# A chain of small products over eight cores: weight-only work, copies and rounding steps take other places in each engine's order

## The chip, the cores and the metric

The kernel runs on all 8 cores of one Trainium2 chip. Each core takes one of eight sequences (256 tokens by 256 features); the weights are the same for all, and the cores don't talk to each other. The metric is device time in microseconds of the slowest core. A core has TensorE (matrix products into PSUM), VectorE, ScalarE and GpSimd for elementwise work, and DMA queues that SyncE and GpSimd issue to. Each engine runs its own instructions in order and waits on semaphores.

## The reference, cut to what matters

```python
x = x + attn_a(layernorm(x))   # 16 heads of 16, one K/V head, causal; then gelu MLP 256-1024-256, with biases and layer norms
x = x + ffn(layernorm(x))      # silu(x@gate)*(x@up) @ down, weights rounded to 8-bit floats, width 768
x = x + attn_b(layernorm(x))   # one head of 256, no mask
x = x + ffn(layernorm(x))      # the same weights again
```

All is float32. An accurate product is made of rounded parts: each float32 operand is split into a high part (rounded, type fp32r) and a low part (the rest), and three products (hi*hi, hi*lo, lo*hi) are summed.

## The kernel before, in words

The token axis is cut into two halves of 128 (half 0 and half 1), so most steps exist twice, as in `tr2.0` and `tr2.1`. `ORDER` is a list of steps written by hand, and every engine walks the same list and issues what it has to do in each step. So the order of the list is each engine's order; a step that an engine has no part in costs it nothing. `WARM` lists products of zeros that TensorE runs in the `warm` steps. `BANK` gives each step its PSUM bank, and a step waits until the last reader of what the bank held before is done.

The steps, in order: `bn`, `var`, `ln` are layer norm statistics, variance (its power of -0.5 is taken by GpSimd) and the normalised `hn`; `tr` transposes `hn` on TensorE, and ScalarE and VectorE make the high and low parts (`in_hi`, `in_lo`). `k`, `q`, `selk`, `selq`, `vp` make keys, queries and values, and `kst`, `qst` are copies in a stacked layout. `sm` makes scores, of which VectorE takes row maxima; `mt` transposes the maxima and puts them into `qst` (L581 on ScalarE, L776 on VectorE for `mt.2`); `st` makes shifted transposed scores, of which ScalarE takes exp, and GpSimd clears the masked ones of units 0 and 1. `pv` multiplies with the values, `raw` copies the result (L781, L609), `ta` transposes it, `nrm` divides by the sums, `ts` transposes and splits it (L554 on ScalarE, L760 on VectorE), `wo` is the output product with its residual (L813). `fc` and `proj` are the gelu MLP: for each of four blocks ScalarE takes gelu (L615) and the high part (L619), VectorE the low part (L835). `gu` and `down` are the FFN with six tiles (L629 silu, L844 the product of gate and up, L633 and L849 its parts); `sc3`, `res3` scale and add. `g`, `cq`, `vw`, `sb`, `pt`, `out` are the second attention; `gv`, `dv`, `sc5`, `res5` the second FFN.

Work on weights alone is spread between the steps:
- `tw`, `mqk`, `wvo` are products of the second attention's weights. `wvo.0.2` is a product with bias columns: four products of 256 columns and twenty of one column.
- `ACT_PREP`, `DVE_PREP`, `POOL_PREP` say after which step an engine does a piece of it. For `wo`, `wfc`, `wproj` (`SHIFTED_LO`) ScalarE writes the high part and the negated whole, and GpSimd then issues a DMA that adds the whole, which leaves the low part. For `gate`, `up`, `down` VectorE does steps `m` (binade), `g` (grid), `s` (difference) for each of two chunks, GpSimd adds the grid back by DMA (`b`), and VectorE finishes with `c`, which writes the 8-bit weight. TensorE's `need` waits for all chunks before a weight's first product.

Of the kernel before, what the change touches and what calls it, by code (L numbers as in the profile page):

```python
# [68 lines left out]
WARM = [(0, 10), (2, 4), (5, 3), (0, 3), (0, 3), (0, 1), (0, 5), (0, 3), (7, 11),  # L69
        (5, 1), (6, 1), (7, 11), (5, 1), (0, 3)]  # L70
# [11 lines left out]
        ("tw", 0): (0, 1), ("mqk", 0): 3, ("wvo", 0): (4, 4, 2), ("tr3", 0): 7, ("tr3", 1): 5, ("gu", 0): FFN_BANKS, ("down", 0): (4, 6),  # L82
# [3 lines left out]
BANK |= {("warm", n): b for n, (b, _) in enumerate(WARM)}  # L86
# [5 lines left out]
DVE_PREP = {"var1.1": ["wkv"], "sm.2": ["gate.m0", "gate.m1", "gate.g0"], "mt.2": ["gate.s0", "gate.g1", "gate.s1"],  # L92
# [4 lines left out]

SHIFTED_LO = {"wo": 1, "wfc": 2, "wproj": 2}
# [11 lines left out]
def build(nc, x, columns, rows, wq, wkv, wo, wfc, wproj, w_qk_t, w_v, w_out_t, gate_w, up_w, down_w, out):  # L110
    ctx = ExitStack()
    with ctx:  # L112
# [183 lines left out]
        sel_ok, kst_ok, qst_ok = sem("sel_ok"), sem("kst_ok"), sem("qst_ok")  # L296
# [15 lines left out]
        def last_read(step, i, r):  # L312
# [27 lines left out]
            if step == "selq":  # L340
                return qst_ok, r + 1
# [69 lines left out]
        def _(pool):  # L411
# [17 lines left out]
            def prepare(part):  # L429
                name, n = part[:-1], int(part[-1])  # L430
                if name in SHIFTED_LO:
# [3 lines left out]
                    pool.dma_start(chunk(w[name][1], n, of), chunk(raw[name], n, of), accum_op=ALU.add)\  # L435
                        .then_inc(ready[name], 16)
# [67 lines left out]
        def _(act):  # L504
            def prepare(part):

                name, n = part[:-1], int(part[-1])
                act.wait_ge(loaded[name], 16)
                whole, hi = (chunk(t, n, CHUNKS.get(name, 1)) for t in (raw[name], w[name][0]))
                act.activation(hi, whole, ACT.Copy).then_inc(w_hi_ok[name], 1)  # L510
                if name in SHIFTED_LO:

                    act.activation(chunk(w[name][1], n, CHUNKS.get(name, 1)), whole, ACT.Copy, scale=-1.0)\
                        .then_inc(w_neg_ok[name], 1)
# [9 lines left out]
            for (step, i), parts in ITEMS:  # L524
# [46 lines left out]
                if step == "selq":  # L571
                    for r in parts or range(4):
# [15 lines left out]
                if key == ("nrm", 1):  # L588

                    for r in range(2):  # L590
                        act.wait_ge(*done(("tw", 0), r))
# [9 lines left out]
                if key == ("tr3", 1):  # L601

                    act.wait_ge(*done(("wvo", 0), 2))
                    act.activation(shift[:, :], bank("wvo", 0, 2)[:, H:H + 2 * KT + 1], ACT.Copy).then_inc(shift_ok, 1)
                    act.activation(bvo, bank("wvo", 0, 2)[:, 0:H], ACT.Copy).then_inc(bvo_ok, 1)
# [37 lines left out]
        def _(dve):  # L643
# [8 lines left out]
            def prepare(part):  # L652
# [5 lines left out]
                name, stage, n = part[:-3], part[-2], int(part[-1])  # L658
                whole, g = chunk(raw[name], n), grid_chunk(name, n)
# [37 lines left out]
            for (step, i), parts in ITEMS:  # L697
# [25 lines left out]
                if step in AFFINE and i == 1:  # L723
# [44 lines left out]
                if step == "q":  # L768
                    for j in range(KT):
# [3 lines left out]
                                                 op0=ALU.add, op1=ALU.subtract).then_inc(q_lo_ok, 1)  # L773
                if step == "mt" and i == 2:
# [45 lines left out]
                if key == ("gu", 0):  # L820
# [73 lines left out]
        def _(pe):  # L894
# [41 lines left out]
            def need(*names):  # L936

                for n in names:
                    if n not in seen:
                        seen.add(n)  # L940
                        pe.wait_ge(ready[n], 16 * SHIFTED_LO[n] if n in SHIFTED_LO else CHUNKS.get(n, 1))

            for (step, i), parts in ITEMS:
# [201 lines left out]
                if step == "fc":  # L1145
                    need("wfc")
                    for c in range(FC_CHUNKS):
                        emptied(step, i, c)
                        both([features("wfc", P * (2 * c + j), bank(step, i, c)[:, S * j:S * j + S]) for j in range(2)],
                             "tr2", key)  # L1150
                if step == "proj":

                    need("wproj")

                    def whole(j, c):
                        pe.wait_ge(gelu_hi, c + 1)
# [39 lines left out]
                if step in ("down", "dv"):  # L1196
# [103 lines left out]
```

## Time and profile before

| | us |
|---|---|
| median of 3 runs | 104.14 |
| lowest and highest run | 102.72, 104.59 |
| the profiled execution | 102.5 |
| its span, slowest core (core 1) | 100.8 |
| spans of the cores | 98.0 to 100.8 |
| busy on core 1: TensorE, VectorE, ScalarE, GpSimd | 88.3, 72.6, 58.2, 31.9 |

The span goes from a core's first to its last instruction. TensorE's busy time is modelled and its products overlap, so a busy TensorE is not TensorE at its peak. "Granted clock" is the share of full speed that TensorE got: 1.00 is 2.4 GHz and 0.50 is 1.2 GHz.

### The profile page before, as it was taken

What the parts mean: (1) busy time and instruction counts of PE and PEld (TensorE: products, weight loads), DVE (VectorE), ACT (ScalarE), POOL (GpSimd) and SP (SyncE); (2) the same over time, 40 slices, a digit from 0 to 9 for tenths busy, and PEclk for the clock granted to TensorE, in tenths of its full rate; (3) what the DMA queues carried; (4) which work ended last, traced back from release to release, by engine and by line L of the source; (5) the groups of instructions that cost most, each with busy time, mean ns of one, the idle gap of its engine ahead of it and who ended that gap; (6) DMA issues with size and microseconds to landing.
All of it is one profiled execution on the core that took longest, in us unless ns stands there. A gap on an engine that the chain in (4) does not pass through costs nothing. (4 is left out here: it accounts for less than half of the span.)

```text
span 100.8 us, 1735 instructions; the slowest of 8 cores (98.0 to 100.8 us)
## 1 busy us (share of the span) xinstructions
PE 88.3 (88%) x574; PEld 67.7 (67%) x574; DVE 72.6 (72%) x186; ACT 58.2 (58%) x123; POOL 31.9 (32%) x55
## 2 busy tenths in 40 slices
PE   5929998998699698999599999999989989999960
PEld 2215886765235466789499597999728957489950
DVE  5577537999998568499997854388674788738861
ACT  5245395789798999849960012468513357148700
POOL 6349820427662466156310250000043400400000
PEclk9995899999999999999999998599999999999998
DMA  4699999999849699953992008000000000000003
GB/s 65 136 304 235 318 334 272 349 302 262 254 89 184 133 200 204 211 98 76 196 191 56 0 10 156 0 0 0 0 0 0 7 0 0 3 0 0 7 0 104
DMA packets 6729, 11.98 MB, mean 119 GB/s; under 512 B 832, under 2 KB 4160, under 8 KB 6720
## 3 DMA queue, kind: packets, MB, share of 16 engines
q0 software_dynamic: 1584, 4.72, 24.4%
q1 hardware_dynamic: 5136, 7.15, 23.8%
q8 instruction: 5, 0.08, 0.3%
q14 instruction: 4, 0.03, 0.1%
HBM read 6.88 MB, written 0.26 MB: 71 GB/s over the span
## 5 line engine op out<-in xcount | busy, mean ns | idle before, releaser
L950 PE MATMUL bank<-zeros_b 128*128 128x512 bf16 x60 | 17.7, 427 | 2.1 <-DVE zeros_b L680 1.1
L455 POOL TENSOR_TENSOR rstd<-veps,neg_half 128x1 f32<-128x1 f32 x10 | 6.0, 617 | 30.1 <-DVE veps L716 30.1
L950 PEld LDWEIGHTS bank<-zeros_b 128*128 128x128 bf16 x60 | 6.0, 106 | 8.4 <-issue 2.6
L554 ACT ACTIVATE in_hi<-bank 128x256 fp32r<-128x256 f32 x6 | 2.3, 384 | 15.5 <-PE bank L972 15.5
L844 DVE SCALAR_TENSOR_TENSOR wfc_raw<-bank,columns,wproj_raw 128x256 f32<-128x256 f32 x12 | 5.8, 483 | 4.5 <-ACT wproj_raw L629 2.8
L629 ACT ACTIVATE wproj_raw<-bank,columns 128x256 f32<-128x256 f32 x12 | 5.7, 475 | 5.2 <-PE bank L897 4.9
L796 DVE TENSOR_REDUCE m<-bank 128x2 f32<-128x512 f32 (+1 forms) x12 | 7.5, 683 | 1.1 <-PE bank L1034 1.0
L586 ACT ACTIVATE probs<-bank 128x512 f32<-128x512 f32 x12 | 6.5, 599 | 1.1 <-PE bank L1060 0.9
L1060 PE MATMUL bank<-qst,kst 128*128 128x512 f32 x12 | 4.7, 459 | 1.4 <-DVE qst L776 1.0
L972 PE MATMUL bank<-ident,hn 128*128 128x128 f32 x16 | 3.4, 297 | 2.9 <-DVE hn L721 2.9
L496 POOL TENSOR_SCALAR_AFFINE_SELECT probs<-probs 128x512 f32<-128x512 f32 x6 | 4.4, 752 | 3.9 <-ACT probs L586 3.9
L972 PEld LDWEIGHTS bank<-ident,hn 128*128 128x128 f32 x16 | 1.7, 146 | 5.8 <-DVE hn L721 3.4
L897 PE MATMUL bank<-in_hi,gate_8bit 128*128 128x256 f32 x24 | 5.4, 309 | 0.0
L897 PE MATMUL bank<-in_lo,gate_8bit 128*128 128x256 f32 x24 | 5.4, 310 | 0.0
L897 PE MATMUL bank<-down_8bit,mid_hi 128*128 128x256 f32 x24 | 5.3, 280 | 0.0
L633 ACT ACTIVATE mid_hi<-wfc_raw 128x256 fp32r<-128x256 f32 x12 | 4.9, 411 | 0.6 <-DVE wfc_raw L844 0.6
L897 PE MATMUL bank<-down_8bit,qst 128*128 128x256 f32 x24 | 5.2, 279 | 0.0
L897 PE MATMUL bank<-wproj_hi,mid_hi 128*128 128x256 f32 x16 | 4.1, 286 | 1.2 <-DMA wproj_lo<-wproj_raw 1.2
L849 DVE TENSOR_TENSOR qst<-wfc_raw,mid_hi 128x256 fp32r<-128x256 f32 x12 | 5.0, 417 | 0.3 <-ACT mid_hi L633 0.3
L897 PE MATMUL bank<-in_lo,up_8bit 128*128 128x256 f32 x24 | 5.2, 302 | 0.0
L623 ACT ACT_TABLE_LOAD x4 | 5.1, 1283 | 0.1
L897 PE MATMUL bank<-in_hi,up_8bit 128*128 128x256 f32 x24 | 5.1, 298 | 0.0
(220 smaller groups left out, 267.3 us busy)
## 6 DMA issues: line engine op xcount, KB each, us to landing
wfc_raw<-in_wfc SPq DMA_DIRECT2D x1, 1024.0 KB, 12.6
wproj_raw<-in_wproj SPq DMA_DIRECT2D x1, 1024.0 KB, 15.9
wfc_lo<-wfc_raw POOLq DMA_DIRECT2D x2, 512.0 KB, 4.8
wproj_lo<-wproj_raw POOLq DMA_DIRECT2D x2, 512.0 KB, 5.6
gate_raw<-in_gate_w SPq DMA_DIRECT2D x1, 768.0 KB, 9.0
up_raw<-in_up_w SPq DMA_DIRECT2D x1, 768.0 KB, 13.9
down_raw<-in_down_w SPq DMA_DIRECT2D x1, 768.0 KB, 17.2
gate_raw<-grid POOLq DMA_DIRECT2D x2, 384.0 KB, 4.4
```

The lines of the kernel that those rows point to most:

```text
L455: pool.tensor_tensor(rstd[:, i, c:c + 1], veps[:, i, c:c + 1], neg_half[:, :], ALU.pow)\
L586: act.activation(probs[i][:, r, :], bank(step, i, r)[:, :], ACT.Exp, scale=HD ** -0.5)\
L623: act.activation(scratch[:, :], ident[:, 0:1], NEXT_TABLE[key])
L629: act.activation(silu[:, S * t:S * t + S], bank(step, i, 2 * t)[:, 0:S], ACT.Silu, scale=col["gate_scale"][:, t:t + 1]).then_inc(silu_ok, 1)
L633: act.activation(mid_hi[:, t - 1, :], full[:, S * t - S:S * t], ACT.Copy).then_inc(fuse_hi, 1)
L796: dve.reduce_max(dst, src, axis=AX_X).then_inc(max_ok[i], 1)
L844: dve.scalar_tensor_tensor(out=full[:, f], in0=bank(step, i, 2 * t + 1)[:, 0:S], scalar=col["up_scale"][:, t:t + 1], in1=silu[:, f], op0=A ...
L849: dve.tensor_tensor(mid_lo[:, t - 1, :], full[:, S * t - S:S * t], mid_hi[:, t - 1, :].bitcast(F32), ALU.subtract).then_inc(fuse_lo, 1)
L897: ins = pe.matmul(o, sta, mov, start=(first and n == 0), stop=(last and n == len(products) - 1))
L950: pe.matmul(bank(step, i)[:, :], zeros_b[:, :], zeros_b[:, :].unsqueeze(1).broadcast_to([P, 4, P]), start=True, stop=True)
L972: ins = pe.transpose(bank(step, i)[:, P * k:P * k + P], src[:, P * k:P * k + P], ident[:, :])
L1060: ins = pe.matmul(b[:, :], keys, qst[:, 4 * g:4 * g + 4, tokens(min(i, 1))], start=True, stop=not masked)
```

## The change

Steps and pieces of weight work take other places in the list:
- The six steps `m`, `g`, `s` of gate all come after `mt.2` on VectorE (three stood ahead of it). `st.2` is cut in two around `pv.0`.
- `nrm.0 ts.0 nrm.1 ts.1` instead of `nrm.0 nrm.1 ts.0 ts.1`. ScalarE rounds `wfc2` and `wfc3` after `ts.1`.
- `tw` and half of `wvo` come after `wo`, `mqk` after `proj`, `wvo.0.2` after `down`; warm-up products are fewer (`warm.8` and `warm.10` are gone).
- The low part of `wproj` is no longer made by a DMA: ScalarE rounds chunks 0 and 1, VectorE chunks 2 and 3 (`h`), and VectorE subtracts (`l`). `proj` waits for it chunk by chunk.
- `wfc` is prepared by column blocks, so `fc` starts with the first half landed and waits for the second at block 2.
- One copy to `qst` and the copy `v_t` go from ScalarE to VectorE; `mqk_lo` goes from `tr2` to `tr3`.
- `down.c1` goes from after tile 2 to after tile 5 of `gu`. In `down` and `dv` half 0 is finished first.

```diff
@@ ORDER @@
-    sm.0.01 selq.0.3 sm.0.23 sm.1 mt.0 sm.2.01 st.0.01 sm.2.2 st.0.2 mt.1 sm.2.3 st.0.3 st.1.01 mt.2 st.1.23 st.2
-    pv.0 raw.0 pv.1 pv.2 ta.0 raw.1 ta.1 tw.0 warm.2 nrm.0 nrm.1 ts.0 ts.1 warm.3
-    wo.0 bn2.0 wo.1 var2.0 bn2.1 var2.1 ln2.0 ln2.1 mqk.0 warm.4 tr2.0 wvo.0.0 tr2.1 wvo.0.1 warm.5
-    fc.0 proj.0 warm.6 res2.0 bn3.0 var3.0 res2.1 bn3.1 ln3.0 var3.1 ln3.1 tr3.0 wvo.0.2 tr3.1 warm.7
-    gu.0 down.0 sc3.0 res3.0 sc3.1 bn4.0 res3.1 var4.0 bn4.1 var4.1 ln4.0 ln4.1 warm.8 tr4.0 warm.9 tr4.1 cq.0
-    g.0 cq.1 vw.0 sb.0 sb.1 vw.1 warm.10 pt.0 pt.1 out.0 bn5.0 out.1 var5.0 bn5.1 var5.1 ln5.0 ln5.1 warm.11 tr5.0 warm.12
+    sm.0.01 selq.0.3 sm.0.23 sm.1 mt.0 sm.2.01 st.0.01 sm.2.2 st.0.2 mt.1 sm.2.3 st.0.3 st.1.01 mt.2 st.1.23
+    st.2.01 pv.0 st.2.23 raw.0 pv.1 pv.2 ta.0 raw.1 ta.1 nrm.0 ts.0 nrm.1 ts.1
+    wo.0 bn2.0 wo.1 tw.0 wvo.0.0 var2.0 bn2.1 var2.1 ln2.0 ln2.1 warm.2 tr2.0 warm.3 tr2.1 wvo.0.1 warm.4
+    fc.0 proj.0 warm.5 mqk.0 res2.0 bn3.0 var3.0 res2.1 bn3.1 ln3.0 var3.1 ln3.1 tr3.0 warm.6 tr3.1 warm.7
+    gu.0 down.0 sc3.0 res3.0 bn4.0 sc3.1 res3.1 var4.0 bn4.1 var4.1 ln4.0 ln4.1 wvo.0.2 tr4.0 warm.9 tr4.1 vw.0
+    g.0 cq.0 cq.1 sb.0 sb.1 vw.1 pt.0 pt.1 out.0 bn5.0 out.1 var5.0 bn5.1 var5.1 ln5.0 ln5.1 warm.11 tr5.0 warm.12
...
-WARM = [(0, 10), (2, 4), (5, 3), (0, 3), (0, 3), (0, 1), (0, 5), (0, 3), (7, 11),
-        (5, 1), (6, 1), (7, 11), (5, 1), (0, 3)]
+WARM = {0: (0, 10), 1: (2, 4), 2: (2, 2), 3: (2, 1), 4: (3, 1), 5: (0, 1), 6: (0, 2), 7: (0, 3), 9: (5, 1),
+        11: (7, 11), 12: (5, 1), 13: (0, 3)}
...
-ACT_PREP = {"start": ["wkv0", "wq0"], "sm.1": ["wo0", "wfc0"], "raw.1": ["wfc1", "wfc2", "wfc3"],
-            "ts.1": ["wproj0", "wproj1", "wproj2", "wproj3"]}
+ACT_PREP = {"start": ["wkv0", "wq0"], "sm.1": ["wo0", "wfc0"], "raw.1": ["wfc1"], "ts.1": ["wfc2", "wfc3"], "tw.0": ["wproj0", "wproj1"]}
-DVE_PREP = {"var1.1": ["wkv"], "sm.2": ["gate.m0", "gate.m1", "gate.g0"], "mt.2": ["gate.s0", "gate.g1", "gate.s1"],
+DVE_PREP = {"var1.1": ["wkv"], "mt.2": ["gate.m0", "gate.g0", "gate.s0", "gate.m1", "gate.g1", "gate.s1"],
             "raw.0": ["up.m0", "up.g0"], "nrm.1": ["up.s0"], "ts.1": ["gate.c0", "gate.c1"],
-            "tr2.1": ["up.m1", "up.g1", "up.s1", "up.c0", "down.m0", "down.g0", "down.s0"],
-            "fc.0": ["up.c1", "down.m1", "down.g1"], "ln3.0": ["down.s1"], "tr3.1": ["down.c0"],
-            "gu.0.2": ["down.c1"]}
+            "ln2.1": ["up.m1"], "tr2.1": ["wproj.l0", "wproj.l1"], "fc.0.0": ["wproj.h2", "wproj.h3", "wproj.l2"],
+            "fc.0.1": ["wproj.l3", "up.g1"], "fc.0.2": ["up.s1"],
+            "fc.0": ["down.m0", "down.g0", "down.s0", "up.c0", "down.m1"], "var3.0": ["down.g1"],
+            "ln3.1": ["up.c1"], "tr3.1": ["down.s1"], "gu.0.2": ["down.c0"],
+            "gu.0.5": ["down.c1"]}
-SHIFTED_LO = {"wo": 1, "wfc": 2, "wproj": 2}
+SHIFTED_LO = {"wo": 1, "wfc": 2}
-             "pv.1": ["gate.b1"], "raw.1": ["wfc0", "wfc1", "up.b0", "wproj0"],
-             "fc.0": ["wproj1", "up.b1", "down.b0"], "ln3.1": ["down.b1"]}
+             "raw.0": ["gate.b1"], "raw.1": ["wfc0", "up.b0", "wfc1"], "fc.0": ["up.b1", "down.b0"], "ln3.1": ["down.b1"]}
...
+                if name == "wproj":
+                    whole, hi, lo = (chunk(t, n, CHUNKS[name]) for t in (raw[name], *w[name]))
+                    if stage == "h":
+                        dve.wait_ge(loaded[name], 16)
+                        dve.tensor_copy(hi, whole).then_inc(wproj_hi_dve, 1)
+                    else:
+                        dve.wait_ge(*((w_hi_ok[name], n + 1) if n < 2 else (wproj_hi_dve, n - 1)))
+                        dve.tensor_tensor(lo, whole, hi.bitcast(F32), ALU.subtract).then_inc(ready[name], 1)
+                    return
...
-                    for t in range(MT_FF - 2):
-                        for j in range(HALVES):
-                            product(j, t, mid_hi, fuse_hi)
+                    for j in range(HALVES):
+                        for t in range(MT_FF + 1):
+                            if t < MT_FF and (j == 0 or t > 1):
+                                product(j, t, mid_hi, fuse_hi)
                             if t > 0:
-                                product(j, t - 1, mid_lo, fuse_lo)
...
+                                ins = product(j, t - 1, mid_lo, fuse_lo)
+                            if j == 0 and t in (4, 5):
+                                product(1, t - 4, mid_hi, fuse_hi)
```

## Rows read from the trace of the kernel before

**Rows 1.** Spans and mean granted clocks of the cores, cores 1 and 3.
```profile
core 1: 100.8 us, clock 0.961
...
core 3: 98.9 us, clock 1.000
```

**Rows 2.** Timeline of core 3, VectorE: start, duration, line, operation, [idle before <-releaser].
```profile
25.43 0.70 DVE L776 TENSOR_SCALAR qst<-bank 32x512 fp32r<-32x512 f32 x1
...
27.11 0.98 DVE L670 TENSOR_SCALAR grid<-grid 128x768 f32<-128x768 f32 x1
...
29.12 0.69 DVE L781 COPY att_raw<-bank 128x512 f32<-128x512 f32 x1
...
37.35 0.42 DVE L813 TENSOR_TENSOR wo_raw<-bank,base 128x256 f32<-128x256 f32 x1
...
39.83 0.93 DVE L721 TENSOR_SCALAR hn<-wo_raw,mv,rstd 128x256 f32<-128x256 f32 x2 [0.26 <-POOL rstd L455]
```

**Rows 3.** Timeline of core 3, GpSimd, the two selects beside VectorE's grid steps.
```profile
25.75 1.94 POOL L496 TENSOR_SCALAR_AFFINE_SELECT probs<-probs 128x512 f32<-128x512 f32 x2 [1.23 <-ACT probs L586]
```

**Rows 4.** Timeline of core 3, ScalarE, the split of the attention output.
```profile
35.33 0.66 ACT L554 ACTIVATE ao_hi<-bank 128x256 fp32r<-128x256 f32 x2
```

**Rows 5.** Timeline of core 3, TensorE, from the maxima to proj.
```profile
24.21 0.60 PE L1043 MATMUL bank<-ident,m 128*128 128x128 f32 x4
...
35.86 0.36 PE L897 MATMUL bank<-wo_hi,ao_hi 128*128 128x256 f32 x1
...
40.57 1.03 PE L897 MATMUL bank<-wout_raw,wvb_raw 128*128 128x256 f32 x4
41.44 0.38 PE L967 MATMUL bank<-ident,hn 128*128 128x128 f32 x2
...
42.78 0.36 PE L897 MATMUL bank<-in_hi,wfc_hi 128*128 128x256 f32 x1
...
49.94 0.35 PE L897 MATMUL bank<-wproj_hi,mid_hi 128*128 128x256 f32 x1 [1.24 <-DMA wproj_lo<-wproj_raw]
```

**Rows 6.** Timeline of core 3, VectorE and then TensorE, from fc's end to tr3.
```profile
49.75 2.49 DVE L835 TENSOR_TENSOR qst<-wfc_raw,mid_hi 128x512 fp32r<-128x512 f32 x4
...
54.24 0.42 DVE L813 TENSOR_TENSOR gate_raw<-bank,base 128x256 f32<-128x256 f32 x1 [0.46 <-PE bank L897]
...
57.01 0.95 DVE L674 TENSOR_TENSOR down_raw<-down_raw,grid 128x768 f32<-128x768 f32 x1
...
58.91 0.41 DVE L721 TENSOR_SCALAR hn<-gate_raw,mv,rstd 128x256 f32<-128x256 f32 x1 [0.66 <-POOL rstd L455]
...
57.42 1.03 PE L897 MATMUL bank<-wout_raw,columns 128*128 128x256 f32 x4
58.29 1.84 PE L897 MATMUL bank<-columns,wqk 128*128 128x1 f32 x16
...
60.44 0.42 PE L972 MATMUL bank<-ident,hn 128*128 128x128 f32 x2
```

**Rows 7.** Busy time by engine in stretches of gu, core 3 and core 1 (PEclk: granted clock).
```profile
62.00:66.00 4.00, 4.00 (x37) 4.00 (x36) 3.10 (x10) 2.88 (x8) 0.00 (x0) 1.00 0.02 3
...
62.40:65.80 3.40, 3.40 (x19) 3.40 (x18) 1.47 (x6) 1.26 (x3) 0.00 (x0) 0.52 0.02 3
```

**Rows 8.** Timeline of core 1, TensorE, the first fc product.
```profile
43.15 0.36 PE L897 MATMUL bank<-in_hi,wfc_hi 128*128 128x256 f32 x1
```

**Rows 9.** Timeline of core 3, VectorE and TensorE, gu and down, in order of time.
```profile
61.42 0.48 PE L897 MATMUL bank<-in_hi,gate_8bit 128*128 128x256 f32 x2
...
65.37 0.55 DVE L678 TENSOR_SCALAR down_8bit<-down_raw 128x768 fp32r<-128x768 f32 x1
...
67.17 0.51 PE L897 MATMUL bank<-down_8bit,mid_hi 128*128 128x256 f32 x3
...
67.48 0.48 DVE L844 SCALAR_TENSOR_TENSOR wfc_raw<-bank,columns,wproj_raw 128x256 f32<-128x256 f32 x1
...
69.59 0.42 DVE L856 TENSOR_TENSOR base<-bank,rows 128x256 f32<-128x256 f32 x1 [0.72 <-PE bank L897]
```

More of the change, by code:

```diff
@@ L80 @@
         ("pv", 0): 3, ("pv", 1): 7, ("pv", 2): 7, ("ta", 0): 3, ("ta", 1): 6, ("ts", 0): 5, ("ts", 1): 2,
[1 row of a table removed]
-        ("tw", 0): (0, 1), ("mqk", 0): 3, ("wvo", 0): (4, 4, 2), ("tr3", 0): 7, ("tr3", 1): 5, ("gu", 0): FFN_BANKS, ("down", 0): (4, 6),
[1 row of a table added]
+        ("tw", 0): (0, 1), ("mqk", 0): 4, ("wvo", 0): (6, 6, 1), ("tr3", 0): 7, ("tr3", 1): 5, ("gu", 0): FFN_BANKS, ("down", 0): (4, 6),
         ("tr4", 0): 7, ("tr4", 1): 5, ("g", 0): (2, 3), ("cq", 0): 6, ("cq", 1): 6, ("vw", 0): 0, ("vw", 1): 1,
@@ L372, in chunk, with part @@
             return flat(t)[:, width * n:width * n + width]
+        def part(name, t, n, of):
+            if name == "wfc":
+                return t[:, :, INTER // of * n:INTER // of * (n + 1)]
+            return chunk(t, n, of)
         def grid_chunk(name, n):
@@ L427, in _, with prepare @@
             pool.memset(flat(vaug), 1.0).then_inc(m_clear, 1)
-            def prepare(part):
-                name, n = part[:-1], int(part[-1])
+            def prepare(work):
+                name, n = work[:-1], int(work[-1])
                 if name in SHIFTED_LO:
@@ L434, in prepare @@
                     pool.wait_ge(w_neg_ok[name], CHUNKS.get(name, 1) // of * (n + 1))
-                    pool.dma_start(chunk(w[name][1], n, of), chunk(raw[name], n, of), accum_op=ALU.add)\
-                        .then_inc(ready[name], 16)
+                    pool.dma_start(part(name, w[name][1], n, of), part(name, raw[name], n, of), accum_op=ALU.add)\
+                        .then_inc(lo_landed[name][n], 16)
                 elif name in shapes:
@@ L571, in _ @@
                 if step == "selq":
-                    for r in parts or range(4):
+                    for r in [r for r in parts if r > 0]:
                         act.wait_ge(*done(key, r))
@@ L587, in _ @@
                             .then_inc(exped[i], 1)
-                if key == ("nrm", 1):
+                if step == "tw":
                     for r in range(2):
-                        act.wait_ge(*done(("tw", 0), r))
+                        act.wait_ge(*done(key, r))
                         act.activation(chunk(wqk, r), bank("tw", 0, r)[:, :], ACT.Copy).then_inc(wqk_ok, 1)
@@ L600, in _ @@
                     act.activation(flat(wvo_hi), bank(step, i)[:, :], ACT.Copy).then_inc(wvo_hi_ok, 1)
-                if key == ("tr3", 1):
+                if step == "wvo" and parts == [2]:
                     act.wait_ge(*done(("wvo", 0), 2))
                     act.activation(shift[:, :], bank("wvo", 0, 2)[:, H:H + 2 * KT + 1], ACT.Copy).then_inc(shift_ok, 1)
+                if key == ("vw", 0):
                     act.activation(bvo, bank("wvo", 0, 2)[:, 0:H], ACT.Copy).then_inc(bvo_ok, 1)
@@ L773, in _ @@
                                                  op0=ALU.add, op1=ALU.subtract).then_inc(q_lo_ok, 1)
+                    dve.tensor_scalar(v_t[VT, :], bank("k", 0)[VT, 0:S], col["bkv"][VT, :], None, ALU.add)\
+                        .then_inc(vt_ok, 1)
+                if key == ("selq", 0) and 0 in parts:
+                    dve.wait_ge(*done(key, 0))
+                    dve.tensor_copy(qst[0:STACK, 0:2, :], blocks(bank(step, i, 0)[0:STACK, :], 2)).then_inc(qst_first, 1)
                 if step == "mt" and i == 2:
@@ L819, in _ @@
                         .then_inc(wvo_ok, 1)
-                if key == ("gu", 0):
+                if key == ("tr3", 1):
+                    dve.wait_ge(mqk_hi_ok, 1)
+                    dve.tensor_tensor(flat(w["mqk"][1]), bank("mqk", 0)[:, :], flat(w["mqk"][0]).bitcast(F32),
+                                      ALU.subtract).then_inc(mqk_ok, 1)
+                if key == ("vw", 0):
                     dve.wait_ge(shift_ok, 1)
@@ L1151, in _ @@
                 if step == "proj":
-                    need("wproj")
                     def whole(j, c):
+                        pe.wait_ge(ready["wproj"], c + 1)
                         pe.wait_ge(gelu_hi, c + 1)
```

54 lines of the change are left out of this document (30 added, 24 removed), and 2 rows, old and new, of the table BANK.

## The prediction, made before the changed kernel was run

> **What bounds the kernel now.** I read the spans of the cores first. The slowest core (1) takes 100.8 us, core 3, with a granted clock of 1.000, takes 98.9 [rows 1]. So there are two clocks to keep apart. Core 3 shows what the program costs by itself, and all times below are its times; core 1 shows what a fall of TensorE's clock adds. Then I read the timeline engine by engine. No single engine is the bound: the end is set by a relay in which the in-order queue of VectorE is late in one place, ScalarE's in another, a DMA in a third.
>
> Attention: VectorE's statistics for the last score group (L776) start at 25.43, though its transposes on TensorE started at 24.21 and took 0.60, so were done by 24.8: grid steps for the gate weights stand ahead of it [rows 2, 5]. Later ScalarE is the late one: the split of the attention output (L554) runs at 35.33, behind roundings of wfc and copies of wqk, and the first wo product follows at 35.86 [rows 4, 5].
>
> Stage fc to gu: the second transpose pair of tr2 starts at 41.44, behind four weight products (from 40.57, 1.03), though the two hn it needs are finished at 39.83 + 0.93 = 40.76 [rows 2, 5]. The first fc product starts at 42.78, and the first proj product waits 1.24 for wproj_lo's DMA [rows 5]. After proj VectorE adds the residual at 54.24, then runs 0.95 of grid work (L674) ahead of the second half's variance, and the second hn comes at 58.91 after waiting for GpSimd [rows 6]. TensorE is by then inside 16 one-column products (1.84) and takes the last transposes at 60.44 only, 1.1 after that hn is ready [rows 6]. gu starts at 61.42 [rows 9].
>
> The clock: in 62.4 to 65.8 core 1 was granted 0.52, near the 1.2 GHz level; core 3 had 1.00 (2.4 GHz) in the same stage [rows 7]. Core 1 had just come through the same one-column products. Core 1 ended 1.9 later than core 3 [rows 1]; 0.4 of it is there already when fc starts, at 43.15 against 42.78 [rows 5, 8], so the fall costs about 1.5.
>
> **The change, part by part.**
>
> *Statistics first.* L776 goes at 24.85 instead of 25.43, 0.6 earlier. But VectorE now idles from about 23.5 to 24.85, and all six grid steps of gate stand between L776 and the copy L781, where three stood. Four single-source steps at 0.55 and two differences at 0.95 (L674) are 4.1; two of the four fall beside GpSimd's two selects, where such a step took 0.98 [rows 2, 3, 6, 9], so I take 4.8, between 4.1 and 5.8 (all four slow). L781 moves from 29.12 to 25.55 + 4.8 = 30.35, 1.2 later. Splitting st.2 around pv.0 ends the pv work about 0.8 earlier, and nobody can use it while L781 is late. The Trainium skill (SBUF — State Buffer, "Who interferes with whom") has VectorE's two-port steps and GpSimd exclude each other for a whole instruction. Here both lengthen (0.55 to 0.98; a select averages 0.97), which agrees in kind; by a full lock-out up to 0.3 more would fall on L781, inside the bound above.
>
> *ScalarE's roundings behind the splits.* With only wfc1 after raw.1, ScalarE is free at about 32.1, so ts.0 is split when it comes. The chain is now VectorE's: L781 ends 31.05, two up steps 1.1, normalisation 0.8 (32.95), transposes 0.45, split 0.38, its low part 0.4 (34.2), and only behind that the second normalisation (35.0), since the order now reads nrm.0 ts.0 nrm.1. TensorE begins wo near 35.4 instead of 35.86. VectorE has still to do up.s0 (0.95), a low part (0.4) and two gate roundings (1.0) before the residual: 37.3 against 37.35 [rows 2]. So this whole part gives about 0; bounds 0.7 better (4.1) and 1.0 worse (5.8).
>
> *tw, wvo and mqk elsewhere.* tw (1.0) and half of wvo (0.9) fill TensorE between wo and tr2, while VectorE is in the layer norm: hidden. tr2.1 starts at about 40.75 instead of 41.44. Of these 0.7 the affine work of ScalarE (three in a row) eats 0.3: fc starts at 42.35, -0.4. The late roundings of wfc reach ScalarE's end by 37.9; GpSimd waits for them ahead of the variance of tr2, and is needed there at 38.7: hidden with 0.3 to spare (issue included). Their DMA has some 5 us to land before the third fc block at about 45.4: hidden; uncovered it would cost what it is late. wfc by column blocks doubles the runs per partition and halves their length; no row prices that, and 2 us of cover lie over it.
>
> *wproj_lo from a DMA to VectorE.* The 1.24 wait goes. VectorE takes on six operations of 0.35 to 0.62. Its queue from the first gelu low part (fc start + 3.2) is: 4 gelu low parts and 2 wproj low parts at 0.62 (four in 2.49, L835 [rows 6]), two copies at 0.35, five single-source steps at 0.5 to 0.55, two differences at 0.95 less overlap: 8.8 in all, ending at 42.35 + 12.0 = 54.35. TensorE finishes proj near 53.9, 2 earlier than before, but the residual add waits for VectorE: 54.35 against 54.24. The gain of the removed wait is thus swallowed. It comes back behind it: no L674 (0.95) before the second variance, one grid step (0.55 to 0.98) before res2.1 instead, and no one-column products in front of tr3.1. Adding up: residual, statistics and variance 1.25, grid step 0.6, the second half's residual, statistics, ln3.0 and variance 1.65, GpSimd 0.55, hn 0.45 and hand-overs 0.1 give tr3.1 at 58.95 instead of 60.44, and gu at 59.95 instead of 61.42: -1.5 in total so far. mqk_lo and down.s1 stand between tr3.1 and gu's first VectorE step, 1.55 in a gap of about 1.3: at most 0.2, gone after one tile.
>
> *down.c1 moves from gu.0.2 to gu.0.5.* TensorE's down products wait for both chunks of down. c1 used to run at 65.37, down started at 67.17 with no wait [rows 9]. Now c1 stands behind the last L844 (67.48) and the low part after it (to 68.25), and takes 0.55: 68.8, so TensorE stands for 1.65. Half 0 is now done after 14 products instead of 19, so its scaling starts at 70.7 against 69.59 [rows 9]; half 1 needs all 24 and bn4.0 now stands ahead of sc3.1 (0.25). Sum at tr4.1: +1.4.
>
> *wvo.0.2 in place of warm.8.* It costs 3.0 (57.42 to 60.44) [rows 6] and takes the place of 11 warm-up products. It delays tr4.0 by 0.5, and tr4.1 not at all. vw.0 before g.0 with both cq's ahead of sb puts 0.25 in front of sb.0 and takes 0.15 away at VectorE's low part: +0.1. In dv, half 0 ends earlier, half 1 decides: 0, within 0.1.
>
> *Sum without the clock:* -0.4 - 1.1 + 1.4 + 0.1 = 0.0.
>
> *Clock.* In front of gu there are now eight real mqk products in place of the one-column ones, so the fall worth 1.5 should go. After down nothing but four real and twenty one-column products, transposes and one warm-up product run until vw.0: TensorE looks as it did before the fall of core 1. Nearest row: 0.52 for 3.4 [rows 7]. There 3.4 at half speed lose 1.7 of work; less what falls on waits, 0.85 to 1.5; I take 1.2. The attention stage also grows poor in products (from 31.9 to 35.4 four transposes); half speed there would mostly fall on wo, tw and wvo, which have 1.3 of slack: 0 to 0.75, I take 0. So 1.5 becomes 1.2: -0.3.
>
> The profiled execution took 102.5 around its span of 100.8; with -0.3 it becomes 102.2. The median of the runs is 104.14, 1.6 above that execution, with runs from 102.72 to 104.59; the same difference on the median gives 103.8.
>
> **Rivals.**
>
> A. The clock holds after down: then 1.5 goes and nothing comes, 104.14 - 1.5 = 102.6; with the attention stage at its good bound (0.7) 101.9. For it: core 3 had the same one-column products as core 1 and kept its clock [rows 6, 7]. Against: it needs all eight cores to keep it, and one-column products stood before core 1's fall too.
>
> B. The other side: the clock falls once more, around the new 1.65 wait ahead of down. Then down's 24 products, 2.8 long, go at half speed and end up to 1.7 later, beside the fall behind it: 103.8 + 1.7 = 105.5. For it: the new wait is longer than the one of 1.24 at proj [rows 5]; against: 1.65 is short beside the 3.0 without real products that core 1 went through [rows 6]. It decides from the point that the fall comes before half of down's products are issued; a later one is the fall that the forecast counts. With the grid steps at their bad bound (1.0), 106.5.
>
> C. ScalarE's late roundings: if its splits are 0.8 later than I have them, GpSimd waits for the last rounding with the layer norm's power queued behind it, and fc starts 0.8 late: 104.6.
>
> D. The whole is a wash because everything moved was hidden: 104.1. The 1.24 wait and the 1.1 at tr3.1 speak against it, but in time it can't be told from the forecast.
>
> **How the numbers follow.** Forecast (gain of 1.5 before gu, 1.4 given back at down, one fall moved) 0.42; A 0.2; B 0.18; C 0.1; D 0.1. The likeliest gives 103.8. 2% is 2.1 us, about what a measurement of this kernel can tell from no change: the bounds are 102.06 and 106.2. Faster: half of A, and 0.07 of the forecast and D from better bounds (the attention stage, a cheaper VectorE queue): 0.17. Slower: half of B, 0.06 of the others: 0.15. Same: 0.68. The range 101.6 to 106.0 takes in A to its good bound and B up to 0.5 below its worst.
>
> **What would show it.** Right: a TensorE wait of about 1.65 ahead of the first down product, released by VectorE; no wait on a wproj DMA; the first residual after proj at VectorE's convenience, TensorE done 0.5 earlier; gu start about 1.5 earlier than 61.42 on a core with full clock; L781 1.2 later; granted clock 1.00 in gu and near 0.5 on several cores behind down. Wrong: gu starting less than 0.8 earlier (VectorE's queue was mis-sized), no wait before down, low clock in gu again, or a wait of GpSimd on ScalarE before tr2.

## The result, and the profile of the changed kernel

| | before | after |
|---|---|---|
| median, us | 104.25 | 107.01 |
| lowest and highest run | 102.72, 104.59 | 106.72, 107.58 |
| profiled execution, slowest core | 102.5, core 1 | 107.58, core 1 |
| its span | 100.8 | 105.9 |

The ratio is 1.046, 95% interval 1.040 to 1.052: slower, and outside the range that I gave. The column before has four runs, one more than the median of 104.14 above.

Two edits that my list of the change leaves out matter below. VectorE's two operations on `z_parts` (two small columns that the `cq` products need) go from `gu` to behind `vw.0`. ScalarE's copies of what `wvo.0.2` makes go from `tr3.1` to behind `wvo.0.2` (`shift`) and behind `vw.0` (the other, `bvo`).

Spans and granted clocks of the cores, after ([rows 1] before):

```profile
core 1: 105.9 us, clock 0.902
...
core 5: 103.5 us, clock 0.961
```

No core keeps its clock now. I call a stretch near half the clock a fall. Core 5 has no fall until 75 and shows what the program costs by itself up to there. To compare kernels I count from VectorE's first reduction of scores ("zero" below: 15.39 on core 3 before, 15.76 on core 1 before; after, 16.32 on core 5 and 15.40 on core 1). Start of each step behind zero, from the timelines:

| | before, core 3 | before, core 1 | after, core 5 | after, core 1 |
|---|---|---|---|---|
| first wo product | 20.47 | 20.46 | 19.85 | 20.35 |
| first fc product | 27.39 | 27.39 | 27.37 | 28.45 |
| first gu product | 46.03 | 46.03 | 44.51 | 45.57 |
| first down product | 51.78 | 53.31 | 51.91 | 52.98 |
| tr4.0 | 57.52 | 59.04 | 57.85 | 58.90 |
| tr4.1 | 58.37 | 59.90 | 58.32 | 59.37 |
| first sb product | 62.02 | 63.55 | 64.73 | 66.94 |
| first res5 (half 0) | 80.06 | 81.57 | 83.40 | 86.63 |

Timeline of core 5 after, VectorE: the statistics copy, `raw.0`, the hn of tr2, the first residual after proj, the second hn of tr3, `down.c1`, the first scaling (answers [rows 2, 6, 9]):

```profile
25.78 0.70 DVE L796 TENSOR_SCALAR qst<-bank 32x512 fp32r<-32x512 f32 x1 [0.92 <-PE bank L1075]
...
31.36 0.69 DVE L801 COPY att_raw<-bank 128x512 f32<-128x512 f32 x1
...
41.03 0.93 DVE L741 TENSOR_SCALAR hn<-wo_raw,mv,rstd 128x256 f32<-128x256 f32 x2 [0.67 <-POOL rstd L462]
...
55.56 0.41 DVE L833 TENSOR_TENSOR gate_raw<-bank,base 128x256 f32<-128x256 f32 x1
...
59.35 0.41 DVE L741 TENSOR_SCALAR hn<-gate_raw,mv,rstd 128x256 f32<-128x256 f32 x1 [0.66 <-POOL rstd L462]
...
67.63 0.55 DVE L698 TENSOR_SCALAR down_8bit<-down_raw 128x768 fp32r<-128x768 f32 x1
...
70.19 0.42 DVE L883 TENSOR_TENSOR base<-bank,rows 128x256 f32<-128x256 f32 x1 [1.67 <-PE bank L924]
```

The same core, TensorE (answers [rows 5, 6, 9]):

```profile
43.69 0.36 PE L924 MATMUL bank<-in_hi,wfc_hi 128*128 128x256 f32 x1 [0.15 <-issue]
...
56.03 1.99 PE L924 MATMUL bank<-wqk 128*128 128x256 f32 x8 [0.50 <-DVE gate_raw L833]
...
59.82 0.44 PE L1002 MATMUL bank<-ident,hn 128*128 128x128 f32 x2 [0.48 <-DVE hn L741]
...
60.83 0.48 PE L924 MATMUL bank<-in_hi,gate_8bit 128*128 128x256 f32 x2
...
68.23 0.51 PE L924 MATMUL bank<-down_8bit,mid_hi 128*128 128x256 f32 x2 [1.48 <-DVE down_8bit L698]
...
72.02 1.84 PE L924 MATMUL bank<-columns,wqk 128*128 128x1 f32 x16
...
74.64 0.40 PE L1002 MATMUL bank<-ident,hn 128*128 128x128 f32 x2
...
80.61 0.35 PE L924 MATMUL bank<-z_parts,in_hi 128*128 128x2 f32 x2 [1.03 <-DVE cq L855]
```

Up to tr4.1 the program does what was forecast: gu 1.5 earlier, a wait of 1.48 ahead of down, tr4.1 where it was (58.32 against 58.37). Behind it stands something new: `cq.1` waits 1.03 for VectorE's read of `cq.0`. The same way before the change, core 3, from tr4.1 to the first sb product (77.41 - 73.76 = 3.65):

```profile
73.76 0.44 PE L972 MATMUL bank<-ident,hn 128*128 128x128 f32 x2 [0.20 <-DVE hn L721]
...
77.41 0.28 PE L897 MATMUL bank<-in_hi,mid_hi 128*128 128x256 f32 x1
```

And then the clock. Busy time by engine in stretches of core 1, after (the number behind POOL is the granted clock; [rows 7] before), and the clock line of the page in 40 slices:

```profile
34.00:41.00 7.00, 5.59 (x25) 5.47 (x26) 5.67 (x17) 3.87 (x9) 3.25 (x5) 0.52 0.85 156
41.00:61.00 20.00, 18.36 (x130) 15.48 (x128) 17.69 (x39) 11.48 (x24) 5.51 (x7) 1.00 0.34 63
61.00:75.00 14.00, 12.51 (x102) 12.00 (x101) 11.02 (x29) 6.85 (x16) 2.11 (x3) 0.99 0.15 29
75.00:88.70 13.70, 12.21 (x55) 11.17 (x54) 6.34 (x21) 4.80 (x13) 2.14 (x3) 0.51 0.01 2
...
PEclk9999999999999558999999999999655557999999
```

The fall in gu is gone. Two others took its place, both near the 1.2 GHz level: 7 us in the attention stage, on six of the cores at least in part (five of these reach fc 0.9 to 1.1 late, core 7 does not), and 13.7 behind down. On core 5 the second one is 75 to 78.5 and again 81.8 to 85. All eight cores have one there.

From the table, core 1 after against core 1 before: fc +1.06; fc to gu -1.52; gu to tr4.1 -0.07, which is +1.47 for the program (13.81 on core 5 against 12.34 on core 3 before) and -1.54 for the old fall in gu; tr4.1 to the first sb product +3.92; from there to res5 +1.67. The sum is 5.06 at the first res5. The last residual comes 5.44 later, because half 1's now follows half 0's by 1.17 and not by 0.79; and zero itself comes 0.36 earlier in the span, so that the spans differ by 5.1.

### The profile page after: what moved, and what is told of

It reads as the page before. It is cut to its first block, busy times and chain, and to the rows that moved or that the text cites. A ratio compares the mean times of both kernels' runs of the same rounds, so it can differ in the third digit from the quotient of the medians.

```text
span 105.9 us, 1706 instructions; the slowest of 8 cores (103.5 to 105.9 us)
## 1 busy us (share of the span) xinstructions
PE 91.2 (86%) x554; PEld 71.7 (68%) x554; DVE 76.2 (72%) x194; ACT 54.8 (52%) x115; POOL 31.6 (30%) x53
## 4 chain that ended last, share of the span: by engine, by line
PE 55%; DVE 24%; ACT 7%; issue 5%; DMA 3%; POOL 2%; POOLq 1%; SPq 0%; DVEq 0%
PE bank L924 39%; PE bank L1002 4%; PE bank L980 3%; DMA x_in<-in_x 3%; DVE qst L860 2%; DVE grid L690 2%; DVE gate_raw L694 2%; ACT probs L593 2%; DVE grid L685 2%; PE bank L1161 2%; POOL rstd L462 2%; DVE hn L741 1%; PE bank L1066 1%; PE bank L1063 1%; DVE bnst L725 1%
## 5 line engine op out<-in xcount | busy, mean ns | idle before, releaser
L980 PE MATMUL bank<-zeros_b 128*128 128x512 bf16 x40 | 13.6, 468 | 1.1 <-DVE zeros_b L700 1.1
L980 PEld LDWEIGHTS bank<-zeros_b 128*128 128x128 bf16 x40 | 4.4, 115 | 5.5 <-issue 2.7
L924 PEld LDWEIGHTS bank<-down_8bit,mid_hi 128*128 128x128 f32 x24 | 4.3, 188 | 1.9 <-DVE down_8bit L698 1.7
L924 PE MATMUL bank<-in_hi,gate_8bit 128*128 128x256 f32 x24 | 4.9, 286 | 0.0
L924 PE MATMUL bank<-in_lo,gate_8bit 128*128 128x256 f32 x24 | 4.8, 282 | 0.0
```

The costliest lines, as they stand in the source:

```text
L924: ins = pe.matmul(o, sta, mov, start=(first and n == 0), stop=(last and n == len(products) - 1))
L980: pe.matmul(bank(step, i)[:, :], zeros_b[:, :], zeros_b[:, :].unsqueeze(1).broadcast_to([P, 4, P]), start=True, stop=True)
```

## The experiments

Each was timed beside the kernel before on the same chip; the ratio is to that, with its 95% interval. The chips differ between groups of runs, so compare ratios, and not medians, across them.

### What stands behind down, and the attention's clock (e1 to e4)

**e1** puts `wvo.0.2` (with ScalarE's copies of its results) and the 11 products of zeros back to their places before:

```diff
- ... tr3.0 warm.6 tr3.1 ...  ln4.0 ln4.1 wvo.0.2 tr4.0
+ ... tr3.0 wvo.0.2 warm.6 tr3.1 ...  ln4.0 ln4.1 warm.8 tr4.0   (warm.8: 11 products)
```

> The changed kernel with one part undone: wvo.0.2 (four products of 256 columns and twenty of one column) stands between tr3.0 and tr3.1 again, with its copies on ScalarE at tr3.1, and the eleven warm-up products stand behind down. Theory C (the clock): the long stretch at the lower level behind down is what the change lost; it goes, the way from tr4.0 to the first sb product is 4.5 us as before the change instead of 6.9 to 7.8, and 3.4 to 4.6 us come back. The late tr3.1 comes back too (+1.1), and perhaps the fall in gu (+1.5): about 104.5 us, 104 to 106. Theory O (the new order vw, g, cq, cq makes the chain long by itself, with VectorE's z and cq work in it): tr4.0 to sb stays at 6.5 or more, and the time is 107 us or above.

Measured: 109.04, ratio 1.059 [1.051, 1.067], by ratio slower than the changed kernel (1.046). The long fall between tr4 and sb is gone, yet that way takes 6.45 to 6.47 on every core and not the 4.5 of theory C: theory O was right. With `wvo.0.2` at tr3 gu starts at 47.4 to 49.4 behind zero, against 44.5 to 45.6 in the changed kernel, and some cores still had the attention's fall. What is lost there is more than the clock gives back behind down.

**e2** adds products of zeros to the attention: 4 ahead of ta.0, 3 behind ta.1, 7 between ts.0 and nrm.1.

```diff
- raw.0 pv.1 pv.2 ta.0 raw.1 ta.1 nrm.0 ts.0 nrm.1 ts.1
+ raw.0 pv.1 pv.2 warm.14 ta.0 raw.1 ta.1 warm.15 nrm.0 ts.0 warm.16 nrm.1 ts.1
```

> The changed kernel with 14 more warm-up products where TensorE waits in the attention stage: 4 ahead of ta.0, 3 behind ta.1, 7 between ts.0 and ts.1. Theory C: the fall at 34 to 41 us, seen on six of eight cores of the changed kernel, is made by the few products there; it goes, and the cores that had it reach fc 1.0 us earlier relative to the first score reduction (27.4 instead of 28.4). 106.0 us. Theory Q (the way from wo to fc is long because of VectorE's and GpSimd's queues, and the low clock is hidden): fc stays at 28.4 and the time at 107.0.

Measured: 105.95, ratio 1.029 [1.018, 1.041]. Core 1 in the stretch of the first row above:

```profile
34.00:41.00 7.00, 5.49 (x36) 4.02 (x35) 5.97 (x18) 4.76 (x10) 3.55 (x4) 1.00 0.90 166
```

The clock is 1.00 there on all eight cores, and fc starts at 27.36 to 27.45. So the attention's fall was worth 1.06, and the extra products cost nothing. The fall behind down stays, but on cores 0, 2 and 7 it begins only at the first sb product. These three show what the changed program itself costs there, with `wvo.0.2` where the change puts it. Core 2, TensorE, then VectorE:

```profile
72.39 0.41 PE L1002 MATMUL bank<-ident,hn 128*128 128x128 f32 x2
...
77.09 0.35 PE L924 MATMUL bank<-z_parts,in_hi 128*128 128x2 f32 x2 [0.97 <-DVE cq L855]
...
77.53 0.37 PE L924 MATMUL bank<-in_hi,mid_hi 128*128 128x256 f32 x1
...
75.11 0.16 DVE L849 CAST z_parts<-shift 128x2 fp32r<-128x2 f32 x1
```

From tr4.1 to the first sb product it takes 77.53 - 72.39 = 5.14 at a granted clock of 1.00 (5.15 on cores 0 and 7), against 3.65 before.

**e3** has the edits of both.

> The changed kernel with both edits of the two runs before this one: wvo.0.2 between tr3.0 and tr3.1 with eleven warm-up products behind down, and 14 more in the attention stage. Theory C: with the clock held nearly everywhere what is left is the change without its clock, which I put at 0.0 against the kernel before, plus 1.1 for tr3.1: 103.5 to 105 us, and the two gains add up. Theories O and Q: 106 us or more.

Measured: 107.05, ratio 1.039 [1.029, 1.048], above what I expected. Three cores now hold a clock of 1.000 to the end, and so this run splits clock from order, with `wvo.0.2` at tr3. Core 1, TensorE, then VectorE, then GpSimd:

```profile
77.32 0.44 PE L1002 MATMUL bank<-ident,hn 128*128 128x128 f32 x2 [0.20 <-DVE hn L741]
78.32 0.36 PE L924 MATMUL bank<-wvo_hi,in_hi 128*128 128x256 f32 x1 [0.56 <-ACT in_hi L563]
...
81.41 0.38 PE L924 MATMUL bank<-z_parts,in_hi 128*128 128x2 f32 x2 [0.73 <-DVE z_parts L851]
...
82.48 0.35 PE L924 MATMUL bank<-z_parts,in_hi 128*128 128x2 f32 x2 [0.47 <-DVE cq L855]
...
82.92 0.37 PE L924 MATMUL bank<-in_hi,mid_hi 128*128 128x256 f32 x1
...
80.05 0.63 DVE L849 CAST z_parts<-shift 128x2 fp32r<-128x2 f32 x1
80.72 0.64 DVE L851 TENSOR_TENSOR z_parts<-shift,z_parts 128x2 fp32r<-128x2 f32 x1
81.28 0.86 DVE L761 SCALAR_TENSOR_TENSOR mid_hi<-bank,shift,mid_hi 128x256 fp32r<-128x256 f32 x2
...
79.92 1.42 POOL L496 TENSOR_TENSOR y<-gate_raw,probs 128x256 f32<-128x256 f32 x2
```

At full clock tr4.1 to the first sb product takes 82.92 - 77.32 = 5.60, against 3.65 before. Three waits make most of it: 0.56 ahead of vw.0, which `cq.0` used to fill; 0.73 for z_parts; 0.47 for the read of `cq.0`, since both cq products share bank 6 and now follow each other, and that read is queued behind the low parts of `g`. The wait for z_parts belongs to this place of `wvo.0.2`: GpSimd's additions run beside the two operations here. In the changed kernel and in e2 those additions start behind them, and both operations took 0.16 on all eight cores.

**e4** is the kernel before without `warm.8`.

```diff
- ln4.0 ln4.1 warm.8 tr4.0
+ ln4.0 ln4.1 tr4.0
```

> The kernel before the change with one edit: the eleven warm-up products behind down (warm.8) are left out. They compute nothing. Theory C: the granted clock falls behind down on most cores and the way from tr4.0 to the output products grows by 2 to 4 us: 106 to 108 us. Theory O: those products hold nothing up and hold nothing, 104.2 us as before or slightly less.

Measured: 105.60, ratio 1.026 [1.014, 1.038]. All eight cores fall behind tr4, tr4.0 to the first sb product takes 6.8 to 7.1 instead of 4.5, and only clock does it, as no order changed. Core 0, busy time in a stretch behind tr4:

```profile
76.50:80.00 3.50, 3.50 (x18) 3.50 (x18) 1.16 (x3) 0.95 (x2) 1.47 (x3) 0.50 0.00 0
```

### The order of the second attention (e5, e9)

```diff
- ... tr4.1 vw.0 g.0 cq.0 cq.1 sb.0      (z_parts at vw.0)
+ ... tr4.1 cq.0 g.0 cq.1 vw.0 sb.0      (e5 on e3, z_parts at gu; e9 on the changed kernel, z_parts at tr4)
```

> The changed kernel with both edits of e3_both (wvo.0.2 at tr3, warm.8 behind ln4.1, extra products of zeros in the attention), and on top of it the order of the kernel before in the second attention: cq.0 g.0 cq.1 vw.0, with the two z_parts copies at gu. Theory (the order itself costs 2.0 between tr4 and sb.0, at full clock: z_parts late behind vw.0's low part, and the two cq products in one bank): from tr4 to the first sb product 4.5 instead of 6.46 on a core with clock 1.00, and the median 2.0 below e3_both (107.05), 105.0. Rival (the order costs 0.1, as I had predicted, and the 2.0 is rather left from the clock or from wvo.0.2's place): 6.3 or more stays, and the median is within 0.5 of 107.05.

Measured: 106.35, ratio 1.019 [1.009, 1.029]. The profiled core 2:

```profile
76.14 0.44 PE L1002 MATMUL bank<-ident,hn 128*128 128x128 f32 x2 [0.20 <-DVE hn L741]
...
79.83 0.28 PE L924 MATMUL bank<-in_hi,mid_hi 128*128 128x256 f32 x1
```

3.69 instead of 5.60, on all eight cores alike (tr4.0 to sb: 4.5). The stretch says 1.9. The ratio fell from 1.039 to 1.019, about 2 us; the runs scatter by more than that (104.56 to 108.08), so the stretch is the better witness.

> The changed kernel as it is (wvo.0.2 behind down, no extra products), with one thing undone: cq.0 g.0 cq.1 vw.0 again, and the two z_parts copies at tr4. Theory (the order costs 2.0 at any clock, and the fall of the clock behind down is a matter of its own): 2.0 off the stretch from tr4 to the first sb product on every core, the fall of the clock still there on all eight, median 105.0 against 107.01. Rival (the two go together: the waits inside that order, 1.5 of them, are what keeps the clock down): the fall becomes shorter as well or goes, median 104.0 or less.

Measured: 105.67, ratio 1.036 [1.023, 1.050]. Core 0, on which the clock held behind down, TensorE:

```profile
73.54 0.41 PE L1002 MATMUL bank<-ident,hn 128*128 128x128 f32 x2
74.69 0.38 PE L924 MATMUL bank<-z_parts,in_hi 128*128 128x2 f32 x2 [0.74 <-DVE z_parts L851]
...
77.83 0.28 PE L924 MATMUL bank<-in_hi,mid_hi 128*128 128x256 f32 x1
```

That is 4.29 from tr4.1 to sb. Against e2's 5.14 the order is worth 0.85 at full clock, with `wvo.0.2` behind down. It is not the 1.9 that e3 and e5 show with it at tr3. The 0.64 over the 3.65 before comes with `wvo.0.2`'s new place: its results and so z_parts are late, and `cq.0` waits 0.74 for them. From tr4.0 to sb core 0 took 4.76; the six cores with a whole fall took 7.2 to 7.3. In the changed kernel it was 6.9 to 8.0, 8.04 on core 1. Behind sb the gain is larger: sb to res5 came back from 19.69 on core 1 to 18.0 on every core, since the fall now ends at sb. From tr4.1 to res5 the slowest core took 27.26 in the changed kernel and takes 24.87 here, 2.4 less, of which the order at full clock explains at most 0.85. The rival was half right: the fall stays on seven cores, but it is shorter.

### The wait ahead of down (e6, e10)

```diff
- "gu.0.2": ["down.c0"], "gu.0.5": ["down.c1"]
+ "gu.0.2": ["down.c0", "down.c1"]                (e6, on e3)
- "var3.0": ["down.g1"], ... "tr3.1": ["down.s1"]
+ "var3.0": ["down.g1"], "var3.1": ["down.s1"]    (e10, with e6's edit, on e5)
```

> e3_both with down.c1 back behind tile 2 of gu. Theory (down waits for that rounding, as predicted with 1.65, and what was given back there reaches the end): no wait of TensorE on VectorE ahead of the first down product, gu to down 5.9 instead of 7.4, half 1's scaling 1.4 earlier, median 105.65. Rival (hidden: behind down TensorE or VectorE is late by as much for another reason, such as half 1 needing all 24 products): the wait goes, but tr4.1 comes under 0.5 earlier, median 106.6 or more.

Measured: 107.59, ratio 1.043 [1.032, 1.054]. Core 3, VectorE:

```profile
68.16 0.56 DVE L697 TENSOR_SCALAR down_8bit<-down_raw 128x768 fp32r<-128x768 f32 x1 [1.04 <-DMA down_raw<-grid]
```

The first down product comes 1.2 earlier, but the first scaling does not move (56.57 behind zero in both): VectorE stands 1.04 for the DMA that adds down's second grid, with two tiles queued behind. The rival held, by a mechanism neither had named.

> e5_second_order with down.s1 behind var3.1 (in VectorE's wait for GpSimd there) instead of behind tr3.1, and down.c1 behind tile 2 of gu. e6 showed that down.c1 early alone gains nothing: VectorE then waits 1.04 for the DMA that adds down's second grid. Theory (what holds the start of down is the place of down.s1, which starts that DMA, and not the place of down.c1): tr3.1 0.3 later, no wait at the first down product and none on that DMA, and the first scaling 8.2 behind gu's start, as in the kernel before, instead of 9.4; with the 0.3 a net 0.9 off 106.35. Rival (the order of down's products, half 0 ahead, is what costs): the waits go but the scaling still comes 9.0 or more behind gu's start.

Measured: 104.68, ratio 1.018 [1.003, 1.033]. No wait at either place; the scaling starts 8.21 behind gu (9.35 in e6), and res5 at 81.2 behind zero against 82.3 in e5. What held down was the late `down.s1`, which starts that DMA.

### Other places for wvo.0.2 (e7, e8, e11, e12)

```diff
- fc.0 proj.0 warm.5 mqk.0 ... tr3.0 wvo.0.2 warm.6 tr3.1
+ fc.0 proj.0 warm.5 wvo.0.2 mqk.0 ... tr3.0 warm.6 tr3.1       (e7, on e3; e8 with the edits of e5 and e6 too)
+ fc.0 wvo.0.2 proj.0 warm.5 mqk.0 ... tr3.0 warm.6 tr3.1       (e11, on e10, with the next two lines)
- POOL_PREP "raw.1": ["wfc0", "up.b0", "wfc1"]
+ POOL_PREP "raw.1": ["wfc0", "up.b0"], "ln2.1": ["wfc1"]
- down.0 ... ln4.1 wvo.0.2 tr4.0
+ down.0 ... ln4.1 warm.8 wvo.0.2 tr4.0                         (e12: warm.8 is 4 products)
```

> e3_both with wvo.0.2 between proj and mqk instead of between tr3.0 and tr3.1. TensorE waits there for the layer norm, about 4.6 between the end of proj and tr3.0, of which mqk takes 2. Theory (the 24 products of wvo.0.2 cost 2.7 only because they stand on the path at tr3; in front of mqk they are free): gu starts 44.5 behind the first score reduction, as in the changed kernel, instead of 47.2, clock still near 1.0 behind down, median 104.3. Rival 1 (proj's last products and mqk are pushed so that mqk's copies delay tr3): gu at 46 or later. Rival 2 (the one-column products ahead of mqk bring the fall of the clock into gu on some cores, as in the kernel before): granted clock near 0.5 in gu, that core 1 to 1.5 later.

Measured: 107.15, ratio 1.041 [1.033, 1.049]. Both rivals: gu at 46.15 on the two cores with full clock in that stage (mqk ends late and ScalarE's copy of it stands ahead of the split of tr3), and 47.5 to 47.8 on the others, whose mqk products run at half clock right behind the twenty one-column ones. Core 0, TensorE (mqk took 1.99 above):

```profile
57.45 3.40 PE L924 MATMUL bank<-wqk 128*128 128x256 f32 x8
```

> The edits of e5, e6 and e7 together. If the three theories hold and their gains add up: 2.0 + 1.4 + 2.7 below e3_both = 101.0, and faster than the kernel before (102.65 in its last runs). If they overlap (for instance TensorE's wait at down is replaced by one on down's second chunk from its DMA, since gu starts 2.7 earlier): 102 to 103, the same as before.

Measured: 103.82, ratio 1.008 [1.003, 1.013]. Clean cores end at 80.9 behind zero, four others at 82.5 with the fall ahead of gu.

> e10 with two more edits: wvo.0.2 in front of proj, where TensorE is ahead of VectorE, instead of at tr3, and the issue of wfc's second DMA on GpSimd behind ln2.1 instead of in front of var2. Theory: fc starts 0.3 earlier (27.05 behind the first score reduction), proj's end comes 1.1 later instead of the 2.7 at tr3, and the one-column products have dense ones behind them, so the clock holds: gu near 45.6, end 79.2 behind the first score reduction on a clean core, against 80.06 in the kernel before; 102.0 or less. Rival (one-column products bring a fall wherever they stand): proj or the products behind it at half clock on some cores, 1.5 later, 103 to 104.

Measured: 105.26 against 103.52, by four runs too scattered (103.01 to 106.25) for an interval. fc starts at 26.81, 0.56 earlier; gu at 46.5 and not 45.6, as VectorE now waits 1.36 for proj. GpSimd beside the changed kernel's, first after (core 5), then e11 (core 3):

```profile
39.21 1.20 POOL L442 DMA_DIRECT2D wfc_lo<-wfc_raw  x1 [0.89 <-ACT wfc_lo L522]
39.95 1.57 POOL L462 TENSOR_TENSOR rstd<-veps,neg_half 128x1 f32<-128x1 f32 x2
```

```profile
37.88 0.56 POOL L461 TENSOR_TENSOR rstd<-veps,neg_half 128x1 f32<-128x1 f32 x1 [1.40 <-DVE veps L735]
38.60 0.69 POOL L461 TENSOR_TENSOR rstd<-veps,neg_half 128x1 f32<-128x1 f32 x1 [0.16 <-DVE veps L735]
39.26 1.25 POOL L441 DMA_DIRECT2D wfc_lo<-wfc_raw  x1
```

> The changed kernel with what helped in the runs before, and wvo.0.2 left where the change puts it, behind down: extra products of zeros in the attention, down.s1 behind var3.1 and down.c1 behind tile 2 of gu, the issue of wfc's second DMA behind ln2.1, the old order of the second attention, and four products of zeros (0.9) in front of wvo.0.2. Theory (each part has its own price and they add up: fc 26.8, gu 44.3, first scaling 52.5 and tr4 57.3 behind the first score reduction, 4.8 to the first sb product and 18.0 from there to the end; the four dense products hold the clock): 80.1 behind the first score reduction on every core, against 81.6 on the slowest cores before: 102.0 to 102.5. Rival (dense products ahead of the twenty one-column products do not help, as it is what stands directly in front of tr4 that counts): the clock falls behind tr4 as in the changed kernel, 7.3 from tr4 to the first sb product, 82.6 at the end and 104.5.

Measured: 104.15, ratio 1.014 [1.009, 1.019]. gu came at 44.6, the scaling at 52.8. Two cores held the clock and end at 80.4; the others ended at 81.9 to 83.8. Four products ahead of the one-column ones are not enough. No version beats the kernel before.

## Why the prediction was wrong, point by point

- **Statistics first, ScalarE behind the splits.** Right: `raw.0` 15.04 behind zero, 14.96 predicted; the first wo product 0.62 earlier, 0.46 predicted.
- **tw, wvo, mqk elsewhere: fc -0.4.** Missed: -0.02. GpSimd's powers ran late, behind the issue of wfc's second DMA, which waits for ScalarE's late rounding. I had it "hidden with 0.3 to spare". e11 and e12 moved that issue and fc came 0.56 earlier (26.81). It is rival C in mechanism, with a smaller size.
- **wproj on VectorE, tr3: -1.1.** Right in kind, 0.4 too small: fc to gu took 17.14 against 18.64, 1.5 less. That gu came the predicted 1.5 earlier is luck in part, as this miss and fc's cancel. The place of `wvo.0.2` carries the gain: back at tr3 it makes gu 2.7 later at full clock (47.2 in e3, 44.5 in e2). The residual came 11.87 behind fc (12.0 predicted) and was VectorE's.
- **down.c1 later: +1.4.** The wait was 1.48 (1.65 predicted), and tr4.1 ended within 0.1 of the forecast. But the cause was named one step too late: with `down.c1` in its old place the DMA started by the late `down.s1` takes the wait (e6), and only both together give it back (e10).
- **vw.0 before g.0: "+0.1"; wvo.0.2: "tr4.1 not at all".** This step failed. tr4.1 came on time, but the way from it to sb grew by 1.49 at full clock (5.14 in e2 against 3.65): 0.85 by the order (e2 against e9) and 0.64 by `wvo.0.2` behind down (e9 against before). I counted products ahead of sb and not who waits: `vw.0` waits for in_hi in front of `g`, and two `cq` share a bank whose reader stands behind the low parts of `g` (0.97 in e2). With `wvo.0.2` at tr3 the same order costs more, 1.91 (e3 against e5), as the two operations on z_parts then take 0.63 and 0.64 beside GpSimd's additions, and 0.16 elsewhere. The Trainium skill (SBUF — State Buffer, "Who interferes with whom") has a VectorE operation with two SBUF inputs contend with a GpSimd one that reads SBUF; the trace agrees for the subtraction of that pair.
- **dv.** As forecast ("half 1 decides"): at full clock the last residual comes 18.84 behind sb, against 18.81 before. Half 0's comes 0.35 earlier (17.67 in e3 and on the changed kernel's core 7, 18.02 to 18.04 before).
- **Clock: 1.5 becomes 1.2.** This step failed in size, twice. The fall in gu went (1.54, priced at 1.5). The attention, priced at 0 with 0.75 as its bound, cost 1.06 on the slowest core (e2). Behind down I took one fall of 3.4 as the nearest row; it lasted 13.7 on core 1. Of the 3.92 + 1.67 behind tr4.1 the program at full clock is 1.49 - 0.35, which leaves 4.45 for the clock against 1.2. Clock and order don't add freely. With the old order a fall costs 2.6 before sb (e4: 7.1 against 4.5; e9: 7.33 against 4.76) and nothing behind it in those two runs, though two cores of e12 lost 0.7 there.
- **Sum.** On core 1, predicted 0.0 and -0.3. Measured: -0.05 (program up to tr4.1) + 1.49 - 0.35 + 1.06 - 1.54 + 4.45 = 5.06. The last term is what the others leave, and no run isolates it.
- **Rivals.** B had the side right and the place wrong: from 62 to 73 all eight cores were granted 1.00, so the wait ahead of down brought no fall. A and D are out.

What stays open: why some cores fall and others don't under the same program (two of eight keep the clock in e12), why core 1's fall behind down lasted so long, and whether other real products would hold the clock behind down where four of zeros don't.

## What to carry to other kernels

Before two products of an in-order engine swap places, list for each what else it fills and who reads its bank; a product that waits for nothing is worth most in front of one that waits. Price a stretch without dense products by how long the dense work behind it is, because at half clock that work and not the gap is what gets longer, and do it on every core. If a wait is undone and nothing moves, look one step further up its chain for the DMA that it covered.

## What the runs showed of the hardware that I had not expected

- Eleven products of zeros in an idle gap are worth 2.6% of this kernel (e4): without them the clock fell on all eight cores. Fourteen in the attention's gaps cost nothing and gave back 1.06 (e2).
- Wherever the twenty one-column products stood, some or all cores had a fall soon after them: behind down (changed kernel), ahead of mqk (e7), ahead of proj (e11, three cores), ahead of gu [rows 6, 7]. TensorE looks busy through them by the profile (1.84 for sixteen). That they are the cause is not shown: in e4 all cores fell behind tr4 with none there, and two cores of e12 kept the clock behind them.
- A copy of two columns went from 0.16 to 0.63 beside GpSimd's additions (e3), on every core of the four runs in which they met.
